# Value products of four heads together, stacks in fewer transfers, own values with the values loaded

**Trace summary.** One profiled execution on the slowest core, in us unless ns is written; L12 is line 12 of the kernel. 1 busy time (PEld: TensorE's weight loads), 2 busy tenths in 40 slices (PEclk: granted clock), 3 DMA queues, 4 the chain that ended last, 5 costly groups with the idle time before them and its releaser, 6 DMA issues.

```text
span 417.0 us, 6158 instructions; the slowest of 8 cores (405.3 to 417.0 us)
## 1 busy us (share of the span) xinstructions
PE 363.0 (87%) x2146; PEld 249.9 (60%) x2146; DVE 281.8 (68%) x591; ACT 235.4 (56%) x430; POOL 194.0 (47%) x181
## 2 busy tenths in 40 slices
PE   6999757789889999989978877787879998999997
PEld 2443224566656777656645443675669787895675
DVE  0878977467858898989995686999863215625321
ACT  2766994254626665665764586698446245652221
POOL 8260597396848888798940167277300000000000
PEclk9988866787868888899999989999999798999999
DMA  8903787945735585445510014000678250000000
GB/s 185 323 20 73 201 236 172 208 114 114 130 110 172 160 283 136 141 138 162 164 49 2 1 28 174 2 0 2 277 241 313 77 202 2 0 2 0 2 0 13
DMA packets 18640, 48.23 MB, mean 116 GB/s; under 512 B 2793, under 2 KB 7954, under 8 KB 17202
## 3 DMA queue, kind: packets, MB, share of 16 engines
q1 hardware_dynamic: 18610, 47.84, 39.6%
HBM read 43.40 MB, written 4.44 MB: 115 GB/s over the span
## 4 chain that ended last, share of the span: by engine, by line
PE 53%; DVE 20%; ACT 8%; DMA 7%; POOL 4%; issue 4%; SPq 2%; DVEq 0%; ACTq 0%
PE bank L1486 37%; PE decays L1486 6%; DMA KST<-k_parts 5%; PE bank L1694 4%; DVE XNT L1223 3%; DMA CTXP<-ctxT_dram 2%; SPq L393 2%; DVE rm L1340 2%; DVE DA L1223 2%; DVE stats L1056 1%; DVE bank L1200 1%; ACT decays L751 1%; POOL QK L554 1%; POOL ny L600 1%; PE bank L1865 1%
## 5 line engine op out<-in xcount | busy, mean ns | idle before, releaser
L568 POOL TENSOR_TENSOR scan_mem<-DTU,QTC 128x1024 f32<-128x1024 f32 x32 | 75.5, 2362 | 0.7 <-DVE XNT L1223 0.7
L600 POOL TENSOR_TENSOR ny<-nv,halves_down 128x4 f32<-128x4 f32 (+1 forms) x8 | 7.2, 905 | 108.1 <-DVE nv L1065 108.0
L1486 PE MATMUL bank<-KST,QST 128*128 128x256 f32 (+1 forms) x128 | 32.4, 344 | 17.1 <-DMA KST<-k_parts 12.8
L768 ACT ACTIVATE PRT<-bank 128x512 f32<-128x512 f32 x32 | 19.1, 597 | 48.5 <-PE bank L1486 48.5
L751 ACT ACTIVATE decays<-UD,A 128x510 f32<-128x510 f32 x64 | 41.3, 678 | 6.3 <-DVE XNT L1223 6.0
L1223 DVE TENSOR_TENSOR_SCAN DA<-decays,scan_mem 128x1024 f32<-128x1024 f32 x16 | 36.6, 2289 | 10.2 <-ACT decays L751 3.5
L1694 PE MATMUL bank<-identf,PROD 128*128 128x128 f32 x256 | 37.5, 297 | 0.0
L1486 PEld LDWEIGHTS bank<-KST,QST 128*128 128x128 f32 x128 | 23.0, 224 | 23.4 <-DMA KST<-k_parts 13.1
L1223 DVE TENSOR_TENSOR_SCAN XNT<-decays,scan_mem 128x1024 f32<-128x1024 f32 x16 | 36.5, 2280 | 0.2 <-ACT decays L751 0.2
L579 POOL TENSOR_TENSOR PROD<-XNT,LATER 128x704 f32<-128x704 f32 x14 | 23.6, 1682 | 17.7 <-DVE XNT L1223 17.7
L1486 PE MATMUL bank<-QST,KST 128*128 128x512 f32 x64 | 30.1, 471 | 1.7 <-ACT PRT L768 1.6
(11 more groups left out here) (360 smaller groups left out, 875.3 us busy)
## 6 DMA issues: line engine op xcount, KB each, us to landing
QTC<-rows_b SPq DMA_DIRECT2D x16, 512.0 KB, 5.5
LATER<-rows_b SPq DMA_DIRECT2D x15, 352.0 KB, 4.7
QST<-q_parts SPq DMA_DIRECT2D x64, 64.0 KB, 2.1
KST<-k_parts SPq DMA_DIRECT2D x16, 256.0 KB, 3.6
WEA<-we_dram SPq DMA_DIRECT2D x4, 768.0 KB, 9.5
WQ<-wq_dram SPq DMA_DIRECT2D x1, 2048.0 KB, 7.8
UD<-wo_dram SPq DMA_DIRECT2D x1, 2048.0 KB, 8.6
X<-x_dram SPq DMA_DIRECT2D x1, 1024.0 KB, 8.1
```

Source lines behind the costliest of these rows:

```text
L568: pool.tensor_tensor(DBU[:, m % 2].rearrange("p (k n) -> p k n", k=KD), DTU[:, :, cs], BROW[:, m % 4].unsqueeze(1).broadcast_to([P, KD, 51 ...
L600: pool.tensor_tensor(ny[:, t0:t0 + tiles], nv[:, t0:t0 + tiles], halves_down[:, 0:tiles], ALU.pow).then_inc(ev("root"), 1)
L768: act.activation(PX[:, s % 2, 0:2 * S], bank[KT_BANK][:], ACT.Exp).then_inc(ev("exp0"), 1)
L1486: return pe.matmul(o, l, r, start=start, stop=stop)
```

**Old kernel.**

- time, median of 2 runs: 419.94 us (419.44 to 420.45)
- the profiled execution's own time: 418.75 us
- its span, slowest core (core 2): 417.0 us
- spans of the 8 cores: 405.3 to 417.0 us
- mean granted TensorE clock, cores 2 and 4: 0.893, 0.954
- PE / PEld / DVE / ACT / POOL busy: 363.0 / 249.9 / 281.8 / 235.4 / 194.0 us
- chain that ended last: PE 53%, DVE 20%, ACT 8%, DMA 7%, POOL 4%
- DMA: 18640 packets, 48.23 MB

**Task.**

```python
# layer 0, per batch of 256 tokens, 16 heads of 16: causal attention with ternary weights
attn = jnp.einsum('bhsd,bhtd->bhst', q, k) / np.sqrt(D)
attn = jax.nn.softmax(jnp.where(causal, attn, NEG_INF), axis=-1)
out = jnp.einsum('bhst,bhtd->bhsd', attn, v)
# layer 0, beside it: a selective scan over time, 16 states
def step(state, inp):
    d, b, c, u = inp
    dA = jnp.exp(d[..., None] * A)
    state = state * dA + (d * u)[..., None] * b[:, None, :]
    return state, jnp.einsum('bdn,bn->bd', state, c)
# ... ffn; layer 1: "own" attention against given keys and values,
# cross attention to a context of 64, mixture of experts
```

**Change tried.** The value products of two pairs are issued together every second slot, key half by key half over four groups of output rows, with three probability buffers instead of two. `sum_states` moves within the slot. The third query stack gets the place of a buffer that is free earlier and is zeroed by GpSimd; the integer activations of the output projection move to another place. A stack's queries come in two transfers of 64 rows, the 32 source rows read twice, after the keys; stacks are issued in another order against the parts. In layer 1 the values are the loaded operand and the transposed probabilities the moving one; the result is copied and turned.

```diff
@@ buffers
-        XQ = XNT[:, 0, :].bitcast(BF16)...
+        XQ = [w.bitcast(BF16)... for w in (XNT[:, 0, :], QT[:, 0, :])]
-        PX = PRT[:, 0:2 * 3 * S].rearrange("p (a n) -> p a n", a=2)
+        PX = [PRT[:, 0:3 * S], PRT[:, 3 * S:6 * S],
+              W0T[:, 0:3].rearrange("p j k o -> p (j k o)").bitcast(F32)]
-        QSR = [w[:]...[:, a] for w in (
-            QST0, over("QST1", "QK", [P, 2 * GP * S], F32R)) for a in range(2)]
+        QSR = [w.rearrange("p (j u q) -> p j u q", j=2, u=2) for w in (
+            QST0[:, 0:GP * S], QST0[:, GP * S:], over("QST2", "XNT", [P, GP * S], F32R)[:],
+            over("QST3", "QK", [P, GP * S], F32R, TOK)[:])]
@@ stacks(v)
-                for j in range(2):
-                    for r in range(2):
-                        row = 64 * j + 32 * r
-                        sp.dma_start(QSR[v % 4][row:row + 32, j].bitcast(F32),
-                                     parts[0][b, n, j].rearrange("d w u t -> (d w) (u t)")
-                                     ).then_inc(ev("stack%d" % (v % 2)), 16)
                 sp.dma_start(KSR[v % 4].bitcast(F32), parts[1][b, n]...
+                for j in range(2):
+                    sp.dma_start(QSR[v % 4][64 * j:64 * j + 64, j].bitcast(F32),
+                                 parts[0][b, n, j].rearrange("d w u t -> (d w) (u t)").unsqueeze(0)
+                                 .broadcast_to([2, 2 * HD, 2 * S])).then_inc(ev("stack%d" % (v % 2)), 16)
@@ order of transfers
-            queries_out(2)
             sp.wait_ge(ev("parts0"), 16 * 6)
             sp.wait_ge(ev("zero"), 1)
             stacks(0)
+            stacks(1)
+            queries_out(2)
             queries_out(3)
-            stacks(1)
+            sp.wait_ge(ev("zero"), 2)
+            sp.wait_ge(ev("pre_exp"), 1)
+            stacks(2)
             sp.wait_ge(ev("hi"), 8)
             for b in range(1, B):
                 split_out(b, 1, KHI.bitcast(F32), 0)
             b_rows(2)
-            sp.wait_ge(ev("zero"), 2)
-            sp.wait_ge(ev("pre_exp"), 1)
-            stacks(2)
+            sp.wait_ge(ev("zero"), 3)
+            stacks(3)
             sp.wait_ge(ev("lo"), 8)
-            for b in range(1, B):
-                split_out(b, 1, KT, 1)
+            split_out(1, 1, KT, 1)
             c_rows(2)
+            split_out(2, 1, KT, 1)
+            split_out(3, 1, KT, 1)
             b_rows(3)
-            stacks(3)
@@ GpSimd zeroes the third stack (ScalarE zeroes the fourth alone)
+            pool.wait_ge(ev("w0t"), 4)
+            pool.wait_ge(ev("xq_t"), 2)
+            own(pool.memset(QSR[2][64:, 0].bitcast(F32), 0.0))
+            pool.memset(QSR[2][0:64, 1].bitcast(F32), 0.0).then_inc(ev("zero"), 1)
@@ score banks, and max_rows(g)
-                full, part = SCORE_BANKS[n in (1, 3)]
+                full, part = SCORE_BANKS[n == 1]
+                if g:
+                    pe.wait_ge(ev("on0"), 2 * g - 1)
@@ ScalarE in layer 0
-                    if s >= 2:
-                        act.wait_ge(ev("o_mm"), s - 1)
-                    act.activation(PX[:, s % 2, 0:2 * S], bank[KT_BANK][:], ACT.Exp)
+                    if s >= 3:
+                        act.wait_ge(ev("o_mm"), (s - 1) // 2)
+                    act.activation(PX[s % 3][:, 0:2 * S], bank[KT_BANK][:], ACT.Exp)
-                    if 1 <= s <= 27:
+                    if 3 <= s <= 27:
                         exponentials(s, 0)
-                    if s == 0 or s > 27:
+                    if 0 <= s < 3 or s > 27:
                         exponentials(s, 0)
@@ value products
-            def values(s):
-                pe.wait_ge(ev("exp0"), 2 * s + 2)
-                ...
-                for j in range(2):
-                    h = 2 * (n // 2 + PAIRS // 2 * u) + j
-                    row = 32 * (2 * u + j)
-                    o = bank[O_BANK][row:row + HD + 1, 0:S]
-                    mm(o, V[:, 2 * b, h, :], PX[:, s % 2, j * S:(j + 1) * S], True, False)
-                    ins = mm(o[:, P:], V[:, 2 * b + 1, h, :], PX[:, s % 2, 2 * S + j * P:2 * S + (j + 1) * P], False, True)
+            def values(g):
+                pe.wait_ge(ev("exp0"), 4 * g + 4)
+                ...
+                pe.wait_ge(ev("mr"), (g + 1) // 2 + 1 if g < NPAIR // 2 - 1 else NGRP)
+                for k in range(2):
+                    for u in range(2):
+                        for j in range(2):
+                            h = 2 * (n + PAIRS // 2 * u) + j
+                            row = 32 * (2 * u + j)
+                            o, px = bank[O_BANK][row:row + HD + 1, k * P:S], PX[(2 * g + u) % 3]
+                            px = (px[:, j * S:(j + 1) * S], px[:, 2 * S + j * P:2 * S + (j + 1) * P])[k]
+                            ins = mm(o, V[:, 2 * b + k, h, :], px, k == 0, k == 1)
@@ TensorE's slot
+                if m == 1:
+                    sum_states(0)
                 if m == 2:
                     max_rows(0)
-                    sum_states(0)
...
                     if s >= 0:
                         scores_t0(s)
-                    if s > 0:
-                        values(s - 1)
+                    if s >= 2 and s % 2 == 0:
+                        values(s // 2 - 1)
                     if turnover:
                         max_rows(g)
+                    if s == pairs[0] and m >= 2 and s % 2:
+                        sum_states(m - 1)
                     if s >= 0:
                         scores_t1(s)
-                    if s == pairs[0] and m >= 2:
-                        sum_states(m - 1)
                     if s >= 2 and s % 2 == 0:
                         heads_turned(s // 2 - 1)
+                    if s == pairs[0] and m >= 2 and s % 2 == 0:
+                        sum_states(m - 1)
@@ own values (layer 1): TensorE; ScalarE copies each of the four results between
-                for j in range(2):
-                    h = OH * b + 2 * r + j
-                    for k in range(2):
-                        ins = mm(bank[4][:, h * (HD + 1):(h + 1) * (HD + 1)], PT[:, u % 2, j, k, :],
-                                 V3[:, 2 * b + k, 2 * r + j, :], k == 0, k == 1)
+                for k in range(2):
+                    for j in range(2):
+                        row = 32 * (2 * r + j)
+                        ins = mm(bank[4 + b % 2][row:row + HD + 1, b * P:(b + 1) * P], V3[:, 2 * b + k, 2 * r + j, :],
+                                 PT[:, u % 2, j, k, :], k == 0, k == 1)
+            def own_heads_turned(b):
+                pe.wait_ge(ev("o_out"), NPAIR // 2 + b + 1)
+                pe.transpose(bank[0][:, b * P:(b + 1) * P], OT3[:, b, :], identf[:]).then_inc(ev("o_t"), 1)
```

More of the change, by code:

```diff
@@ L127, in decoder @@
         XNT = sb("XNT", [P, KD, TOK])
-        XQ = XNT[:, 0, :].bitcast(BF16).rearrange("p (t e) -> p t e", t=T)
         XQT = XNT[:, 1, :].bitcast(BF16).rearrange("p (k n) -> p k n", k=KD)
@@ L149, in decoder @@
         QT, KT = QK[:, 0], QK[:, 1]
+        XQ = [w.bitcast(BF16).rearrange("p (t e) -> p t e", t=T) for w in (XNT[:, 0, :], QT[:, 0, :])]
         ATTN = sb("ATTN", [P, 4224])
@@ L230, in decoder @@
         OT = sb("OT", [P, 2, 2, P])
+        OT3 = OT[:].rearrange("p a j q -> p (a j) q")
         OV = OT[:, 0].rearrange("p j q -> p (j q)")
@@ L265, in decoder @@
         ST = [w.rearrange("p (k n) -> p k n", k=KD) for w in (scratch[:, 0:KD * 2 * S], XNT[:, 1, :])]
-        QSR = [w[:].rearrange("p (a j u q) -> p a j u q", a=2, j=2, u=2)[:, a] for w in (
-            QST0, over("QST1", "QK", [P, 2 * GP * S], F32R)) for a in range(2)]
+        QSR = [w.rearrange("p (j u q) -> p j u q", j=2, u=2) for w in (
+            QST0[:, 0:GP * S], QST0[:, GP * S:], over("QST2", "XNT", [P, GP * S], F32R)[:],
+            over("QST3", "QK", [P, GP * S], F32R, TOK)[:])]
         KSR = [w[:].rearrange("p (a u n) -> p a u n", a=2, u=2)[:, a] for w in (
@@ L548, in _ @@
                                    1.0, ALU.add, ALU.mult).then_inc(ev("w0t"), 1)
+            pool.wait_ge(ev("w0t"), 4)
+            pool.wait_ge(ev("xq_t"), 2)
+            own(pool.memset(QSR[2][64:, 0].bitcast(F32), 0.0))
+            pool.memset(QSR[2][0:64, 1].bitcast(F32), 0.0).then_inc(ev("zero"), 1)
+            pool.wait_ge(ev("zero"), 2)
             def low_parts(c, hi, raw, dst, n):
@@ L765, in exponentials @@
                 if kt == 0:
-                    if s >= 2:
-                        act.wait_ge(ev("o_mm"), s - 1)
-                    act.activation(PX[:, s % 2, 0:2 * S], bank[KT_BANK][:], ACT.Exp).then_inc(ev("exp0"), 1)
+                    if s >= 3:
+                        act.wait_ge(ev("o_mm"), (s - 1) // 2)
+                    act.activation(PX[s % 3][:, 0:2 * S], bank[KT_BANK][:], ACT.Exp).then_inc(ev("exp0"), 1)
                 else:
-                    act.activation(PX[:, s % 2, 2 * S:3 * S], bank[KT_BANK][:, 0:2 * P], ACT.Exp
+                    act.activation(PX[s % 3][:, 2 * S:3 * S], bank[KT_BANK][:, 0:2 * P], ACT.Exp
```

(74 more changed lines are left out.)

**Outcome.** New time over old: 1.188, so slower.

The changed kernel takes 500.03 us (median of 12 runs, 493.65 to 516.91) against 419.16 us before (10 runs, 414.85 to 420.89). The ratio is 1.188, 95% interval 1.182 to 1.194: slower by 19%, where 3% faster was forecast. In some executions of every kernel here one die has a lower clock and the time is longer; ratios leave those out, so they do not follow exactly from the medians.

The account below looks back on a forecast made before the run. TensorE was taken to bound the slots from 122 to 180 us, VectorE being tighter from 200 to 233. Gains of 4 + 5 + 5 = 14 us, less 1 us for clock and waits, gave 407 us, 8 in 10 between 400 and 414.

Parts of the forecast that it names:

- denser value products: Layer-0 slots: four heads' value products take 0.9 to 1.0 us instead of 1.82, 0.43 us less a slot; 4 us kept.
- cheaper own values: Own attention, 314 to 330 us: 64 loads of 128 columns, 12.3 us, become loads of 17 columns; 5 us kept.
- the term for the stacks: Query and key stacks: two issues a stack go, third stack sent earlier; 4 us at the start, 1 us later.
- 4 us at the start: Crowded stretch, 66 to 80 us: ScalarE no longer zeroes the third stack, sent ahead of the key parts; saves 4 us.
- strongest way to the other side: Four-head products overlap no more, scans starve, stack waits lengthen: middle gives nothing, own values 3 us; 416 us; within 2% 0.22.
- the slots' limit: 122 to 180 us: a two-head slot of about 4.6 us is TensorE's; VectorE would allow about 4.0.

**Why the prediction was wrong: a copy dimension of 2 stood outermost.**

**Forecast: 407 us, by fewer issues of stacks, denser value products and cheaper own values. Measured: 500.03 us, ratio 1.188 (1.182 to 1.194).** The main cause is the form of the query transfers. The layer-0 attention works on one pair of heads a slot. A stack is what TensorE needs of queries and keys for two pairs, that is for two slots, and it comes from DRAM into one of four buffers. The change fetched its queries in two transfers of 64 rows instead of four of 32.

**The step that failed is the term for the stacks.** The prediction counted it as a gain of 4 + 1 us: "two issues a stack go. I take 4 us at the start and 1 us later, as the bytes read stay". It priced issues and bytes and held the landing (the time from issue to arrival) constant. The runs showed a loss of some 80 us in its place. The source was written with the two copies outermost (2, then 32 rows, then 512 words), and such a transfer runs on 2 DMA engines: the query rows' packets keep 2.1 engines busy at a time, and there are 960 small packets fewer, which is 64 x 16 - 32 x 2. The landings in the slots' chain took 8.1 to 11.5 us, median 8.8, where they had a median of 4.2 before (over all eight cores). What showed it:

- The kernel before with this one edit: ratio 1.200 (1.188 to 1.211), the whole loss.
- The change with four transfers of 32 rows again: lowest 415.99 us, median 423.24, beside 416.12 and 419.71 of the kernel before: no loss.
- The change with 64 rows, each read twice, but rows outermost and copies inside: ratio 0.997 (0.991 to 1.002), no loss, landing in 3.9 us.
- The change with outermost dimension 2 and no row read twice: 494.34 us lowest, 502.00 median, all of the loss.

**Why some 5 us of landing became 80 us.** The stacks have four buffers, and the last transposed scores of a pair (TensorE's second product of its queries and keys) free one only a little over a slot before the scores that need the new stack. That round trip was already on the chain before the change. The kernel before, core 0:

```profile
127.99 0.32 SPq L393
...
129.28 0.42 SPq L393
...
129.75 4.65 DMA KST<-k_parts
...
134.44 2.95 PE bank L1486 x23
...
137.41 0.32 SPq L393
```

From the first issue of one stack (127.99 us) to that of the next (137.41) is 9.4 us for two slots: 1.8 us of issues, 4.65 of landing, 2.95 of TensorE. One of the longer rounds of the changed kernel (core 1) goes from 158.11 to 175.27, 17.2 us:

```profile
158.11 0.55 SPq L393
...
159.26 10.15 DMA QST<-q_parts
...
169.45 3.22 PE bank L1500 x13
172.67 1.90 PE bank L1710 x8
174.57 0.68 PE bank L1500 x4
...
175.27 0.55 SPq L393
```

That is 1.15 us of issues, 10.15 of landing and 5.8 of TensorE. So the landing adds 5.5 us and TensorE 2.9. The same 25 products take 3.2 us at full granted clock (core 4 of the change with 32-row transfers, below); here, from 170 to 175 us, it was 0.50. So the round lost time in two places: in the landing, and in slower products behind it. Over all rounds the stretch of the transposed scores grew by 82.7 us, the span by 82.0.

The prediction saw waits for stacks of 25.9 us, of matmuls and loads together, and priced what the change takes off them; it did not ask how a longer landing would act. Its own strongest way to the other side, 416 us, kept the landing too.

**Forecast: value products of four heads together save 0.43 us a slot, 4 us in all.** The first half was right. At full granted clock the kernel before spent 0.77 us on a pair's products (core 0, 104.26 to the next instruction at 105.03):

```profile
104.26 0.84 PE L1486 MATMUL bank<-PRT,ATTN 128*17 128x256 f32 x8
105.03 0.38 PE L1486 MATMUL bank<-QST,KST 128*128 128x256 f32 x1
```

and the changed kernel 143.50 - 142.73 = 0.77 us on two pairs':

```profile
142.73 0.84 PE L1500 MATMUL bank<-PRT,ATTN 128*17 128x256 f32 x16
143.50 0.39 PE L1500 MATMUL bank<-QST,KST 128*128 128x256 f32 x1
```

Four groups of 17 output columns take the time of two, 0.77 us less in two slots. But these 4 us did not reach the end. The forecast read the slots' limit from core 2, where the granted clock was 0.82 and TensorE busy 57.09 of 58 us. On core 0 (window, us, PE, PEld, DVE, ACT, POOL, granted clock, DMA share, GB/s) it was 1.00, and VectorE (DVE) was fuller than TensorE:

```profile
100.00:180.00 80.00, 70.90 (x603) 51.28 (x602) 74.11 (x111) 52.31 (x100) 73.10 (x37) 1.00 0.63 175
```

And where the stacks' loop binds, time taken out of a slot only counts if it lies between a landing and the next issue. With 32-row transfers the loop of the changed kernel (core 4) reads:

```profile
101.35 0.53 SPq L393
...
103.48 4.47 DMA QST<-q_parts
108.00 1.82 PE bank L1502 x13
109.82 1.02 PE bank L1712 x8
110.84 0.37 PE bank L1502 x4
111.23 0.53 SPq L393
```

The values left this part of the slot, but the moved `sum_states` (L1712, 1.02 us; it adds up the scan's previous state) came in ahead of the last transposed scores, the ones that free the buffer. The round takes 9.9 us, against 9.4: TensorE's part is 3.2 us against 2.95, the issues ahead of the last transfer take 2.1 against 1.8, and its landing 4.5 against 4.65. Whether the sums kept behind those scores would give a gain was not tried; that they lie in the loop is read from the chain, and what it costs is not shown by a run.

With the twelve later stacks left out of both kernels, the change with 32-row transfers took 399.09 against 403.22 us (lowest runs). The stretch of the slots was then 133.3 against 136.0 us (medians of eight cores), and VectorE was busy 77.17 of 80 us in it. So the forecast gain met two limits, the stacks' round trip and VectorE behind it; how it divides between them is not shown.

**Forecast: in layer 1, loading the values in place of the transposed probabilities saves 5 us.** The mis-sized term was the old cost: 64 loads at 192 ns were summed to 12.3 us and set against the 15.19 us of the matmul row, but they belong to the row of the weight loads, and they overlap each other. In the kernel before, a step's values held TensorE from 318.83 to 319.64, 0.81 us, 6.5 us for eight steps; the next step's came at 321.03:

```profile
318.83 0.96 PE L1486 MATMUL bank<-V,PRT 128*128 128x17 f32 x8
...
319.64 1.11 PE L1486 MATMUL bank<-LATER,X 128*128 128x256 f32 x4
...
321.03 0.96 PE L1486 MATMUL bank<-V,PRT 128*128 128x17 f32 x8
```

In the changed kernel the same step takes 398.55 - 398.00 = 0.55 us and comes back every 2.05 us, where it was 2.20 before:

```profile
398.00 0.62 PE L1500 MATMUL bank<-PRT,V 128*17 128x128 f32 x8
398.55 1.13 PE L1500 MATMUL bank<-LATER,X 128*128 128x256 f32 x4
...
400.05 0.62 PE L1500 MATMUL bank<-PRT,V 128*17 128x128 f32 x8
```

Eight steps of 0.15 us would be 1.2 us, but the four turns of the result come in between. From the first values to the product that follows them all, the kernel before took 328.51 - 314.44 = 14.07 us and the changed one 411.57 - 398.00 = 13.57:

```profile
314.44 0.96 PE L1486 MATMUL bank<-V,PRT 128*128 128x17 f32 x8
...
328.51 0.69 PE L1939 MATMUL bank<-identf,LATER 128*128 128x128 f32 x2 [0.81 <-DVE LATER L1402]
```

```profile
411.57 0.44 PE L1966 MATMUL bank<-identf,LATER 128*128 128x128 f32 x2 [0.81 <-DVE LATER L1416]
```

So 0.5 us was kept and not 5. Every core of the change with 32-row transfers gives the same 13.6 us, against 14.1 to 14.6 before.

**Forecast: 4 us at the start, by the earlier third stack.** With 32-row transfers the first transposed scores came at 71.1 to 76.0 us over the eight cores, before at 71.6 to 79.9: a gain of some 3 us by the medians (73.7 against 76.4), and it was given back in the slots, whose stretch went from a median of 139.8 to 143.9 us. The granted clock in that stretch was also lower, 0.84 to 0.96 over the cores against 0.86 to 1.00, so how much of this is the loop and how much the clock is open.

**What to carry to other kernels.**

Before replacing several transfers by one with a broadcast, read its outermost dimension: a copy dimension of 2 in front cost 19% here, and the same transfer with the rows in front and the copies inside cost nothing. When a buffer comes free only shortly before it is needed, price the round trip (free, issue, landing, first use) as a loop. Landing time is paid once per round. While the loop sets the pace, work taken out elsewhere in the slot does not shorten it, and work moved in front of the freeing instruction lengthens it; these two are read from the chain, and no run here tried them alone. Sum waits and loads by the timeline from one instruction to the next, and not by the durations of overlapping instructions, and read the limit of a stage on a core at full clock as well as on the slowest.

**What the runs showed of the hardware.**

- The spread of a transfer over DMA engines can be counted in the profile without a view by engine: small packets (under 512 B) fell by 960 = 64 x 16 - 32 x 2 with outermost dimension 2, and by 512 = 64 x 16 - 32 x 16 with outermost dimension 32. The packets' times agree: 2.1 engines busy at a time with the first, 10.5 with the second (there with key rows among them).
- Two such narrow transfers in a row hold others up as well: the row transfers issued behind them, unchanged in form, went from 5.5 to 10.0 us and from 4.7 to 9.4 us to landing (medians of the pages before and after).
- TensorE's granted clock was lower with the longer waits: 0.72 in the slots of the changed kernel, where core 2 of the kernel before had 0.82 and core 0 had 1.00. Behind a wait of 7.16 us for a stack (core 1) it was 0.50 from 170 to 175 us, the lower of its two levels (1.2 and 2.4 GHz). So part of each round's growth is slower products: eight `sum_states` products took 1.71 to 1.90 us in the changed kernel's chain against 1.02 with 32-row transfers.
